# A graph layer with residual and layernorm: x carried in adj's rows, an end left unsplit, and one stretch of DRAM for each DMA engine

## The edit

1. Order of the work: 8 blocks for both groups without x in their rows (x's first 8 blocks come in two loads of their own, "own"); then 28 blocks for both groups, two at a time, with x's two blocks at the head of each partition's row (9,216 bytes); then blocks 36 to 63 for group 0, for group 1's first half, and 36 to 59 for its second half. x's last 28 blocks come in four loads ("late").
2. x inside adj's rows is split with them, by the same instruction. The rings of split pieces grow from 6,144 to 7,168 columns each.
3. The end: the last four blocks of the last half, not two, are direct, in three loads (chunk 2: four blocks; chunk 3: two and two). Chunks 2 and 3 have a PSUM bank each and are finished one after the other. Both other units are normalised by ACT in one operation per chunk, from a scale and a shift.
4. The residual is laid as one float32 product (with 1/0.9 on the diagonal) and no longer split; the factor 0.9 is dropped from the sums and taken into eps.
5. DRAM: adj has shape (16, STRETCH). Row r holds, piece after piece, what partitions 8r to 8r+7 get in the whole stream. STRETCH is 608,256 floats.

```diff
-RAW_COLUMNS, HEAD_COLUMNS, REST_COLUMNS = 16384, 6144, 6144
-PAIRED = [1] * 3 + [2] * 14 + [1] * 14
-FIRST = [2] * 5 + [1] * 8
-DIRECT = [KS - 2, KS - 1]
-HALF_SIZES = [[2] * 9, [2] * 7 + [1] * 2]
+EPS = 1e-5 / (KEEP * KEEP)
+RAW_COLUMNS, HEAD_COLUMNS, REST_COLUMNS = 16384, 7168, 7168
+OWN_SIZES = [C, C]
+LATE_FROM = 36
+LATE_SIZES = [8, 8, 8, 4]
+DIRECT_BLOCKS = LATE_SIZES[-1]
+DIRECT_FROM = KS - DIRECT_BLOCKS
+ALONE = [1, 1, 2, 2, 2]
+WITH_X = [2] * 14
+FIRST = [2] * 14
+LOW_HALF = [4] * 7
+HIGH_HALF = [4] * 5 + [2] + [1] * 2
+DIRECTS = [(2, DIRECT_FROM, 4), (3, DIRECT_FROM, 2), (3, DIRECT_FROM + 2, 2)]
+def x_columns(i):
+    return PIECES[i][2] * F if X_FROM <= i < X_TO else 0
+def columns(i):
+    gs, _, blocks, row, row_end = PIECES[i]
+    return x_columns(i) + blocks * len(gs) * (row_end - row) * P
+RINGS = 16
+TURNS = P // RINGS
+ENDS = np.cumsum([TURNS * columns(i) for i in range(len(PIECES))]).tolist()
+STEP, OFFSET = 65536, 18432
+STRETCH = -(-DIRECT_ENDS[-1] // STEP) * STEP + OFFSET
...
-                    source = adj[P * (ENDS[i] - columns(PIECES[i])):P * ENDS[i]].rearrange("(p w) -> p w", p=P)
+                    source = adj[:, ENDS[n] - TURNS * columns(n):ENDS[n]].rearrange("ring (turn w) -> ring turn w", turn=TURNS)
                 sp.dma_start(raw_of(load), source).then_inc(landed[load], 16)
...
+            def normalise(u, low, high):
+                act.wait_ge(shift_ready[u], 1)
+                for c in range(low, high):
+                    last = nc.scalar.activation(normed[:, g, c * F:(c + 1) * F], rows_of(g, c), ACT.Identity,
+                                                scale=rstd[:, g, c:c + 1], bias=shift[:, g, c:c + 1])
...
-            make_rows_t(1)
-            for step in range(END_OF_HALF[1] + 1 - END_OF_HALF[0] - HALF_NEWTON_AFTER, NEWTON_STEPS):
-                newton(1, step)
-            make_normed(1)
-            make_var(2)
-            for step in range(NEWTON_STEPS):
-                newton(2, step)
-            make_normed(2)
+            make_last_t(1)
+            dve.wait_ge(chunk_ready[0], 1)
+            make_stats(1, PART)
+            make_var(1, PART).then_inc(var_ready[2], 1)
...
+            dve.wait_ge(chunk_ready[1], 1)
+            make_stats(1, PART + 1)
+            make_var(1, PART + 1).then_inc(var_ready[2], 1)
...
+            make_rstd(2)
...
-            pe.wait_ge(x_direct_ready, 1)
-            multiply_direct(0)
-            multiply_rests(len(PIECES) - 1)
-            multiply_direct(1)
-            pe.wait_ge(last_t_ready, HALVES)
-            turn(2, last_t)
+            multiply_rests(len(PIECES) - 1)
+            multiply_direct(0)
+            pe.wait_ge(last_t_ready, 2)
+            turn(1, PART, last_t, True).then_inc(chunk_ready[0], 1)
+            turn(1, PART + 1, last_t, False)
+            multiply_direct(1)
+            multiply_direct(2).then_inc(chunk_ready[1], 1)
```

More of the change, by code:

```diff
@@ L54, in pieces_of @@
+DIRECT_FROM = KS - DIRECT_BLOCKS
+OWN = sum(OWN_SIZES)
+LATE = KS - LATE_FROM
+ALONE = [1, 1, 2, 2, 2]
[3 more added lines that the diff above has]
+HIGH_HALF = [4] * 5 + [2] + [1] * 2
+def pieces_of(gs, k, sizes, row, row_end):
     pieces = []
[L55 to L58, removed]
-    return pieces
-PIECES = pieces_of([((0,), 0, [1], ALL_ROWS), ((1,), 0, [1], ALL_ROWS), ((0, 1), 1, PAIRED, ALL_ROWS),
-                    ((0,), HALF_FROM, FIRST, ALL_ROWS)])
@@ L64 @@
[L64 to L74, removed]
@@ L77 @@
-ENDS = np.cumsum([columns(piece) for piece in PIECES]).tolist()
-LOADS = []
-for n, (gs, k, _, _) in enumerate(PIECES):
-    if 0 in gs and k % C == 0:
-        LOADS.append(("x", k // C))
+    for size in sizes:
+        pieces.append((gs, k, size, row, row_end))
+        k += size
+    assert k in (OWN, LATE_FROM, DIRECT_FROM, KS)
+    return pieces
+PIECES = pieces_of((0, 1), 0, ALONE, 0, C)
+X_FROM = len(PIECES)
+PIECES += pieces_of((0, 1), OWN, WITH_X, 0, C)
+X_TO = len(PIECES)
+PIECES += pieces_of((0,), LATE_FROM, FIRST, 0, C)
@@ new lines @@
+RINGS = 16
+TURNS = P // RINGS
+ENDS = np.cumsum([TURNS * columns(i) for i in range(len(PIECES))]).tolist()
+DIRECT_ENDS = (ENDS[-1] + np.cumsum([TURNS * P * blocks for _, _, blocks in DIRECTS])).tolist()
+STEP, OFFSET = 65536, 18432
+STRETCH = -(-DIRECT_ENDS[-1] // STEP) * STEP + OFFSET
+OWN_BEFORE = {0: 0, 3: 1}
+LATE_BEFORE = {9: 0, 12: 1, 15: 2, 18: 3}
+H_BEFORE = 7
+LOADS = []
+for n in range(len(PIECES)):
+    if n in OWN_BEFORE:
+        LOADS.append(("own", OWN_BEFORE[n]))
+    if n in LATE_BEFORE:
+        LOADS.append(("late", LATE_BEFORE[n]))
@@ L84 @@
     LOADS.append(("adj", n))
-RINGED = len(LOADS)
-LOADS += [("direct", n) for n in range(len(DIRECT))]
 AT = {load: i for i, load in enumerate(LOADS)}
+RINGED = [load for load in LOADS if load[0] == "adj" or load[0] == "late" and load[1] < len(LATE_SIZES) - 1]
 def around(sizes, ring_columns):
@@ L100, in around, with build @@
     return places, over
[L103 to L110, removed]
-UNITS = [(0, 0, C), (1, 0, PART), (1, PART, C)]
[L113 to L120, removed]
+RAW_PLACE, RAW_OVER = around([columns(i) if what == "adj" else LATE_SIZES[i] * F for what, i in RINGED], RAW_COLUMNS)
+RAW_PLACE = dict(zip(RINGED, RAW_PLACE))
+RAW_NEEDS = {load: AT[RINGED[over]] + 1 if over >= 0 else 0 for load, over in zip(RINGED, RAW_OVER)}
+HEAD_PLACE, HEAD_OVER = around([columns(i) for i in range(len(PIECES))], HEAD_COLUMNS)
+REST_PLACE, REST_OVER = around([columns(i) for i in range(len(PIECES))], REST_COLUMNS)
+RESIDUAL_AT, LAY_AT = 9, 11
+COPY_AT = [LOW + 2, X_TO + 3]
+ROOT_AT = [LOW + 7, HIGH + 6]
+NORMALISE_AT = [LOW + 9, LOW + 10]
+VAR_AT = [LOW + 5, HIGH + 4]
+STD_AT = [LOW + 8, HIGH + 7]
+LAST_T_AT = HIGH + 2
+TURN_AT = [LOW + 4, HIGH + 3]
+UNITS = [(0, 0, C), (1, 0, PART), (1, PART, C)]
+VARS = [1, 1, PART]
+def build(nc, adj, x_own, x_late, h, out):
     fp32, fp32r = mybir.dt.float32, mybir.dt.float32r
@@ L162, in build @@
         acc = [psum(f"acc_{g}") for g in range(G)]
-        tail = [psum(f"tail_{part}") for part in range(HALVES)]
-        rows = [[psum(f"rows_{g}_{part}") for part in range(HALVES)] for g in range(G)]
+        tail = [psum(f"tail_{part}") for part in range(2)]
+        rows = [psum("rows_first"), psum("rows_low")]
+        rows_chunk = [psum("rows_2"), psum("rows_3")]
         landed = {load: sem(f"{load[0]}_landed_{load[1]}") for load in LOADS}
         h_landed = sem("h_landed")
+        direct_landed = [sem(f"direct_landed_{n}") for n in range(len(DIRECTS))]
         head_ready = sem("head_ready")
@@ L178, in build @@
+        chunk_ready = [sem(f"chunk_ready_{c}") for c in range(PART, C)]
         stats_ready = sem("stats_ready")
-        var_ready = sem("var_ready")
+        var_ready = [sem(f"var_ready_{u}") for u in range(len(UNITS))]
         minus_mean_ready = sem("minus_mean_ready")
-        half_std_ready = sem("half_std_ready")
-        centered_ready = [sem(f"centered_ready_{u}") for u in range(len(UNITS))]
+        half_std_ready = [sem(f"half_std_ready_{u}") for u in range(len(UNITS))]
         std_steps = sem("std_steps")
-        rstd_ready = sem("rstd_ready")
@@ L185, in build @@
-        normed_by_dve = [sem(f"normed_by_dve_{u}") for u in range(len(UNITS))]
+        rstd_ready = [sem(f"rstd_ready_{u}") for u in range(len(UNITS))]
+        shift_ready = [sem(f"shift_ready_{u}") for u in range(2)]
+        centered_by_act = sem("centered_by_act")
+        centered_by_dve = sem("centered_by_dve")
         normed_by_act = [sem(f"normed_by_act_{u}") for u in range(len(UNITS))]
+        normed_by_dve = sem("normed_by_dve")
         stored = sem("stored")
         zeroed = sem("zeroed")
+        lift_zeroed = sem("lift_zeroed")
@@ L202, in rest_of @@
         def rest_of(load):
-            what, i = load
-            return x_rest[:, i * C * F:(i + 1) * C * F] if what == "x" else rest[:, REST_PLACE[i]]
+            what, n = load
+            if what == "own":
+                return own_rest[:, own_columns(n)]
+            return late_rest[:, late_columns(n)] if what == "late" else rest[:, REST_PLACE[n]]
         def rows_of(g, c):
-            return rows[g][c // PART][:, c % PART * F:(c % PART + 1) * F]
+            if g == 1 and c >= PART:
+                return rows_chunk[c - PART][:, 0:F]
@@ L210, in chunks_of @@
+            return rows[g][:, c * F:(c + 1) * F]
         def chunks_of(u):
[L211 to L220, removed]
+            return slice(UNITS[u][1], UNITS[u][2])
         @block.sync
         def _(sp):
[L224 to L230, removed]
+            for load in LOADS:
+                what, n = load
+                if load in RAW_NEEDS and RAW_NEEDS[load]:
+                    sp.wait_ge(rest_ready, RAW_NEEDS[load])
+                if what == "own":
+                    source = x_own[:, own_columns(n)]
+                elif what == "late":
+                    source = x_late[:, late_columns(n)]
@@ L240, in _ @@
[L240 to L245, removed]
```

(177 more changed lines are left out.)

239 lines of the change are left out of this document (106 added, 133 removed).

## What the kernel has to compute

```python
# x: 8192 x 128, adj: 8192 x 8192, h: 8192 x 128, all float32
def _L0_gnn_ref(x, adj, h):
    ALPHA = 0.1
    return (1.0 - ALPHA) * (adj @ x) + ALPHA * h
x = _layernorm(x + _L0_gnn_ref(x, adj, L0_gnn_h), axis=-1)   # eps 1e-05, no weights
```

## The kernel as it stood

| | before |
|---|---|
| median of 3 runs | 135.3 us (135.27 to 135.57) |
| the profiled execution, its time | 135.11 us |
| the profiled execution, its span | 133.3 us on the slowest core (131.8 to 133.3) |
| PE busy | 103.3 us (77%) |
| DVE busy | 95.8 us (72%) |
| ACT busy | 82.3 us (62%) |
| DMA packets | 12391, 38.88 MB, mean 292 GB/s |
| ACT waiting for a landed adj piece | 41.4 us |

### Its profile

How to read it: one execution, slowest core, us unless ns; L and a number is a source line. 1 busy time by engine, 2 the same in 40 slices (tenths; PEclk the granted TensorE clock), 3 DMA queues, 4 the chain that set the end, 5 groups by cost and what they waited for, 6 DMA issues and landing times.

```text
span 133.3 us, 1419 instructions; the slowest of 8 cores (131.8 to 133.3 us)
## 1 busy us (share of the span) xinstructions
PE 103.3 (77%) x456; PEld 76.9 (58%) x456; DVE 95.8 (72%) x123; ACT 82.3 (62%) x100; POOL 0.7 (1%) x7
## 2 busy tenths in 40 slices
PE   0349919689798949987999978988696879989940
PEld 0127606466566638665668856655464657978920
DVE  0427458689978649667699858777695898799972
ACT  5343558556655557575577376666676787886921
POOL 2000000000000000000000000000000000000000
PEclk9999999999999999999999999999999999999996
DMA  4999999999999999999999999999999999994031
GB/s 113 192 308 324 331 320 339 336 359 330 331 317 310 347 337 353 289 345 320 350 323 318 323 332 343 323 300 336 321 284 274 356 347 311 326 278 151 11 113 45
DMA packets 12391, 38.88 MB, mean 292 GB/s; under 512 B 1376, under 2 KB 2144, under 8 KB 10592
## 3 DMA queue, kind: packets, MB, share of 16 engines
q1 hardware_dynamic: 12384, 38.80, 90.8%
HBM read 38.27 MB, written 0.52 MB: 291 GB/s over the span
## 4 chain that ended last, share of the span: by engine, by line
DMA 75%; PE 7%; DVE 7%; ACT 4%; SPq 3%; issue 2%; DVEq 0%; ACTq 0%
DMA raw<-adj 75%; DVE rest L438 5%; PE tail L467 4%; ACT head L321 4%; SPq L233 3%; PE acc L467 2%; DVE normed L405 1%; PE rows L515 0%; DVE last_t L355 0%; ACT normed L287 0%; DVE stats L363 0%; DVE rstd L395 0%; ACT half_std L271 0%; DVE std L389 0%; DVE mean_var L367 0%
## 5 line engine op out<-in xcount | busy, mean ns | idle before, releaser
L438 DVE TENSOR_TENSOR rest<-raw,head 128x512 fp32r<-128x512 f32 (+3 forms) x64 | 76.8, 1214 | 29.6 <-ACT head L321 16.7
L321 ACT CAST head<-raw 128x512 fp32r<-128x512 f32 (+3 forms) x64 | 66.7, 1043 | 42.6 <-DMA raw<-adj 41.4
L467 PE MATMUL acc<-head,x_head 128*128 128x512 f32 x110 | 40.4, 435 | 24.0 <-ACT head L321 16.4
L467 PEld LDWEIGHTS acc<-head,x_head 128*128 128x128 f32 x110 | 19.5, 194 | 39.3 <-ACT head L321 31.3
L467 PE MATMUL acc<-head,x_rest 128*128 128x512 f32 x110 | 37.2, 405 | 0.0
L467 PE MATMUL acc<-rest,x_head 128*128 128x512 f32 x110 | 33.3, 397 | 0.0
L467 PEld LDWEIGHTS acc<-head,x_rest 128*128 128x128 f32 x110 | 21.5, 196 | 4.6
L467 PEld LDWEIGHTS acc<-rest,x_head 128*128 128x128 f32 x110 | 21.2, 193 | 4.7
L438 DVE TENSOR_TENSOR x_rest<-raw,x_head 128x512 fp32r<-128x512 f32 x16 | 11.0, 686 | 4.2 <-ACT x_head L321 4.2
L321 ACT CAST x_head<-raw 128x512 fp32r<-128x512 f32 x16 | 9.8, 615 | 2.2 <-DMA raw<-x 2.1
L467 PE MATMUL tail<-head,x_head 128*128 128x256 f32 x34 | 9.5, 300 | 0.3 <-ACT head L321 0.3
(11 more groups left out here) (32 smaller groups left out, 20.5 us busy)
## 6 DMA issues: line engine op xcount, KB each, us to landing
raw<-adj SPq DMA_DIRECT2D x14, 1024.0 KB, 20.8
raw<-adj SPq DMA_DIRECT2D x22, 512.0 KB, 18.6
raw<-adj SPq DMA_DIRECT2D x26, 256.0 KB, 12.2
raw<-x SPq DMA_DIRECT2D x16, 256.0 KB, 18.4
residual<-h SPq DMA_DIRECT2D x1, 512.0 KB, 8.8
raw<-adj SPq DMA_DIRECT2D x2, 128.0 KB, 11.5
direct<-adj SPq DMA_DIRECT2D x2, 128.0 KB, 10.2
out<-normed SPq DMA_DIRECT2D x1, 256.0 KB, 2.0
```

What stands on the lines that cost most here:

```text
L321: nc.scalar.copy(head_of(load), raw_of(load)).then_inc(head_ready, 1)
L438: nc.vector.tensor_tensor(rest_of(load), raw_of(load), head_of(load).bitcast(fp32), ALU.subtract).then_inc(rest_ready, 1)
L467: last = nc.tensor.matmul(bank, x_part[:, (first + j) * F:(first + j + 1) * F], moving[:, j * width + cols.start:j * width + cols.stop], s ...
```

## Forecast, written ahead of the run

The prediction took the stream from DRAM to bound the kernel, with the end behind it also on the path. From 135.3 us it took 1.5 and 1.0 us, giving 132.8 us, range 129.6 to 136.2 us.

## Timing with the edit

Run time went up by 31.6%.

The changed kernel takes 179.8 us (median of 4 runs, 178.29 to 182.06) where the kernel before takes 135.4 us on the same chip: 1.316 times as long, with an interval of 1.308 to 1.324. The profiled execution's slowest core spans 176.9 us against 133.3.

A forecast was written before the change was run, and what follows sets the result against it.

The forecast's parts named there:

- The rate under the new layout: DRAM stream: no row shows what the new layout does to its rate; likeliest worth zero, only widening the range.
- The strongest way to the other side: DRAM stream: sixteen far-apart stretches per core lower 330 to about 318 GB/s, adding 4.4 us: 137.2 us; slower overall 0.24.
- Nothing counted for fewer and longer packets: DRAM stream: about 7,400 packets instead of 12,391, with stretches up to 9 KB, were given no gain.
- 1.5 us off the backlog of split pieces behind the stream: PE's split pieces after the stream's end: four unsplit row blocks instead of two hide part, saving 1.5 us.
- 1.0 us off the last chain: Serial small operations at the end: normalisation leaves DVE and half of one chunk's statistics hide behind direct products, saving 1.0 us.

## Looking back

### Why the prediction was wrong

I predicted 132.8 us with a range of 129.6 to 136.2; it is 179.8, outside on the far side.

**Main cause.** The new DRAM layout turned the source of each load of adj from an access pattern of 128 rows into one of 16 x 8 rows, and in that form a load runs at about 230 GB/s where 128 rows run at 330 to 340. With the layout alone undone the changed kernel took 132.5 us (0.998 of the kernel before); with the layout alone added to the old kernel that one took 174.2 against 132.6. It isn't the distance between the stretches: blocks with 8 KB of gap between their sixteen parts took 178.0 us, pitches of 147 KB, 336 KB, 1.1 MB and 2.4 MB took 175.5 to 179.9 (one to four runs each). And it isn't the gaps: with as many unused bytes, the sixteen parts at the same starting addresses, but the load written as 128 rows, the kernel took 134.3 us. The stream's end moved from 121.6 to 166.0 us of the span, which is the whole loss.

**Why the form costs** is argued, not shown: no record here says which DMA engine served which partitions. What the records show is that a packet of 9,216 bytes took 644 to 680 ns in the changed kernel and 347 ns with the layout undone, nearly twice, with the DMA engines busy all the time in both. The Trainium skill, page DMA: Bandwidth & Descriptors, section The descriptor swizzle, has each engine serve two groups of four neighbouring partitions, 32 apart, which share one port of SBUF. Its section on why a DMA increments its semaphore by 16 takes the number of engines from the slowest dimension of both patterns, 16 engines in either form, and does not say which rows each one then gets. If with 16 as slowest dimension an engine gets eight neighbouring partitions, as the name of the layout assumes, engines four stretches apart write one port at the same time and half of the 16 ports stand idle; half of the 435 GB/s that the page gives for all ports would be 218, an estimate from the page. The 226 to 232 GB/s of the stages with rows of 9,216 bytes lie close to it. The later stages do not: 245 to 249 GB/s with rows of 4 KB, and in the old kernel with the layout added 265 to 328 with rows of 2 KB or less, so half of the ports cannot have been idle there all the time. By that reading the layout's premise, one stretch for the partitions of each engine, didn't hold for the kernel before, and the new form made it hold, at the cost of the ports. A rival is left: the form also changes which rows of DRAM are read at the same moment, even from the same addresses. That the time stayed within 175.5 to 179.9 us at six spacings of the sixteen parts, from 8 KB of gap to 2.4 MB, speaks against DRAM but doesn't rule it out.

**The rate under the new layout, "I put its likeliest worth at zero".** This is the step that failed: the stream, taken to run on at about 330 GB/s, ran at 226 to 249, and its end came 44.4 us later. No row did show what the layout does, but the range then had to be as wide as my ignorance, and above the forecast I gave it 3.4 us. I read the layout only as addresses in DRAM. The diff also changed the pattern of every large load, "(p w) -> p w" into "ring (turn w) -> ring turn w", and I passed over it as notation.

**The strongest way to the other side: far-apart stretches at about 318 GB/s, 4.4 us more, 137.2 us.** The right line of the diff, the wrong mechanism and a tenth of the size; and the range ended at 136.2 us, short of even this rival's time. Distance costs nothing visible up to 2.4 MB under this form, and beside 128 rows it was not tried; only at 4 MiB did it cost (313.8 us).

**Nothing counted for fewer and longer packets.** Right: with the layout undone, 8,790 packets (I had said about 7,400) in place of 12,391 left the time within 0.5%.

**1.5 us off the backlog of split pieces behind the stream.** Measured with the layout undone: PE ended its last split product 5.5 us behind the end of the stream, against 5.6 us before. Nothing came of it. The working was wrong too: I counted all 0.5 MB of the four unsplit blocks, 1.6 us, but two of them had come behind the last split piece before as well, so 0.26 MB was new, 0.8 us. And PE waited 0.41 us for the last subtraction, held up by DVE's steps for the second unit's scale and shift. **1.0 us off the last chain.** It went from 3.8 to 4.2 us: the 16 direct float32 products stand in it with 1.80 us, to which I had given no time, and they eat what the shorter normalisation saves. So even without the layout the forecast of 132.8 against 135.3 us, a gain of 1.8%, would have been wrong, though the 132.5 us look like a hit: the kernel before took 132.6 beside them. The redesign is worth nothing, at 0.998 (0.995 to 1.001).

### What to carry to other kernels

The form of a load is part of its cost: before a layout is changed, write down the access pattern that the instruction ends up with, its slowest dimension first, and keep the 128 partitions there, in the source too. Where a stream slows with its DMA engines fully busy, compare the time of packets of one size; and before distances and banks are blamed, try the same addresses in another form. Extra work put behind the stream "to hide a backlog" is paid in the last chain unless it runs beside something.

### What was not expected of the hardware

- The same bytes of DRAM into the same partitions of SBUF: about 230 GB/s as 16 x 8 rows, 336 GB/s as 128 rows, on 8 cores at once, with rows of mostly 9,216 bytes.
- The price follows the single load: single loads of 128 rows lift the rate to 281 to 327 GB/s for 2 us within a stream of 16 x 8 loads at about 221.
- In the 16 x 8 form short rows lose less. In the old kernel with the layout added, 229 GB/s over the stretch of mostly 8 KB rows, 248 in a later one, 265 to 328 (eight cores) at 145 to 150 us, where rows are 2 KB or less. By packet: 574 to 605 ns against 309 ns for 8,192 bytes, 101 to 133 ns against 84 for 2,048 (each core's median, against the kernel before).
- A pitch of 4 MiB between the sixteen stretches costs another 134 us on top (313.8 against 179.8 us). In one of two runs it did so unevenly: 249 and 252 us on one pair of cores, 300 to 311 us on the others.
- Gaps of 1 KB behind each of the 128 rows may cost a little: 1.014 (1.007 to 1.022), against 0.998 without gaps. Why isn't known.
